# Causal attention's z sums, turns and copies issued up to half a sequence earlier; local attention's turned-probability copy issued ahead of the sum of squares

## What was changed

- Local, VectorE, slots 1 and 3: the copy of the turned probabilities out of bank 7 is issued before the sum of squares instead of behind it.
- Causal, GpSimd: the z sum of sequence s+1 was the first thing in slot 0 of sequence s; now that of sequence s+2 is made in slot 4 of sequence s, behind the normalisation (the first sequence still makes that of s+1 in slot 0).
- Causal, TensorE: turn x2 goes from the middle of slot 3 to the end of slot 2.
- Causal, ScalarE: the copy `high` of the turned x2 (slot 3) and the copy `take_x3` of the turned x3 (slot 7) are issued ahead of the slot's exponentials instead of behind them.

```diff
--- before.py
+++ after.py
@@ -977,10 +977,10 @@
                 ahead = {1: (1, 1), 3: (2, 0)}.get(p)
                 if ahead and not coming(at, ahead[0]):
                     ahead = None
+                if exists(at, p, 2):
+                    take_turned(c - 2)
                 if ahead:
                     sums(l, s + ahead[0], ahead[1])
-                if exists(at, p, 2):
-                    take_turned(c - 2)
                 if p in (0, 2) and coming(at, 1):
                     take_rotated(1 - u, p // 2)
                 if p == 1 and exists(at, 0, 2 * PAIRS):
@@ -1091,6 +1091,7 @@
         bank = M.bank
         block = ctx.enter_context(nc.Block())
         nothing = lambda *a: None
+        nearly = lambda s: isinstance(s, int) and s >= SEQ - 2
 
         def before_start(eng, names):
             for name in names.split():
@@ -1152,9 +1153,11 @@
 
             def slot(s, u, p, first, last, older):
                 g = s * PAIRS + p
-                if p == 0 and not last:
+                if p == 0 and first:
                     sum_z(s + 1)
                 normalise(g, p)
+                if p == 4 and not nearly(s):
+                    sum_z(s + 2)
                 if p == 3 and not last:
                     keep_x2(s + 1, 1 - u)
                 if p == 7 and not first:
@@ -1311,8 +1314,6 @@
                     weigh(s, g - 3, u, p - 3)
                 elif not first:
                     weigh(s - 1, g - 3, 1 - u, p - 3 + PAIRS)
-                if p == 3 and not last:
-                    turn_x2(s + 1, 1 - u)
                 if p == 4 and not first:
                     project_o(s - 1, 1 - u, 0, (S["logits_read"], C + s - 1) if last else (S["v_copied"], C + 4 * s + 5))
                 if p == 6 and not last:
@@ -1327,6 +1328,8 @@
                     turn_prob(g - 2, p - 2 + PAIRS)
                 if p == 0 and not last:
                     turn_z(s + 1, False)
+                if p == 2 and not last:
+                    turn_x2(s + 1, 1 - u)
                 if p == 3 and not last:
                     values(s + 1, 1 - u, 0)
                 if p == 4 and not first:
@@ -1420,15 +1423,15 @@
 
             def slot(s, u, p, first, last, older):
                 g = s * PAIRS + p
+                if p == 3 and not last:
+                    high(s + 1, 1 - u)
+                if p == 7 and not first:
+                    take_x3(s - 1)
                 exponentials(g, p)
                 if p > 2:
                     take_o(s, g - 3, u, p - 3)
                 elif not first:
                     take_o(s - 1, g - 3, 1 - u, p - 3 + PAIRS)
-                if p == 3 and not last:
-                    high(s + 1, 1 - u)
-                if p == 7 and not first:
-                    take_x3(s - 1)
                 if p == 6 and not last:
                     take_values(s + 1, 1 - u, 2)
                 if p == 7 and not last:
```

## What the kernel has to compute

```python
# local attention block, two layers, 8 heads of 64, window 64
q = l2norm(q) * qs;  k = l2norm(k) * ksc
q, k = rotary_xpos(q, k)
o = local_attention(q, k, v)
x = x + o @ wo                      # then a feed-forward part
...
# after it: x = _layernorm(x + block(x))
# causal attention, 16 heads of 64, 256 tokens
q = jnp.einsum('ntc,hdc->nhtd', x, w_q)      # k and v alike
a = jnp.einsum('nhtd,nhsd->nhts', q, k) * scale
a = jnp.where(causal[None, None, :, :], -jnp.inf, a)
a = jax.nn.softmax(a, axis=3)
y = jnp.einsum('nhts,nhsd->nthd', a, v).reshape(n, t, -1)
return y @ w_o                                # x = _layernorm(x + this)
```

## The kernel as it stood

| what | before |
|---|---|
| time, median of 3 (lowest, highest) | 2397.05 us (2393.38, 2398.2) |
| the profiled execution's own time; its span | 2395.64 us; 2393.8 us |
| busy in the span: PE, DVE, ACT, POOL | 1858.2, 1300.5, 1090.3, 992.9 us |
| mean granted TensorE clock, whole span | 0.913 |
| local stage, 340 to 1060 us: PE busy, granted clock | 621.07 of 720 us; 1.00, then 0.96 |
| causal stage, 1300 to 2000 us: PE busy, granted clock | 603.35 of 700 us; 0.93 to 0.98 |
| causal stage, 1300 to 2000 us: DVE, ACT, POOL busy | 402.98, 353.59, 469.13 us |

### Profiler output for the unedited kernel

One profiled execution on the slowest core, in us unless ns is written; L12 is line 12 of the kernel. 1 busy time (PEld: TensorE's weight loads), 2 busy tenths in 40 slices (PEclk: granted clock), 3 DMA queues, 4 the chain that ended last, 5 costly groups with the idle time before them and its releaser, 6 DMA issues. The chain is left out here.

```text
span 2393.8 us, 43204 instructions
## 1 busy us (share of the span) xinstructions
PE 1858.2 (78%) x11618; PEld 1251.0 (52%) x11619; DVE 1300.5 (54%) x3764; ACT 1090.3 (46%) x3565; POOL 992.9 (41%) x1395
## 2 busy tenths in 40 slices
PE   4664888888896888888896888888888887367670
PEld 3543555555533555555534656665666665356660
DVE  4775666666433666666433455556556555344435
ACT  2442556656532666566523444544545453122220
POOL 0001444544201444444403766666666665122234
PEclk8776999999997999999997999999999998688885
DMA  2006990000000000000001000000000000111113
GB/s 103 26 26 80 124 112 0 0 0 0 5 0 10 1 1 0 0 0 0 1 0 75 1 6 6 9 6 6 9 6 6 7 8 10 27 36 34 33 35 105
DMA packets 73592, 54.77 MB, mean 23 GB/s; under 512 B 6640, under 2 KB 69488, under 8 KB 72944
## 3 DMA queue, kind: packets, MB, share of 16 engines
q1 hardware_dynamic: 69104, 44.38, 11.2%
q0 software_dynamic: 4352, 8.95, 1.2%
HBM read 42.27 MB, written 28.48 MB: 30 GB/s over the span
## 5 line engine op out<-in xcount | busy, mean ns | idle before, releaser
L551 POOL TENSOR_TENSOR b_rot<-b_k_unit,b_tables 128x512 f32<-128x512 f32 x64 | 81.7, 1276 | 381.7 <-DVE b_k_unit L916 242.5
L630 PE MATMUL banks<-ident,b_rot 128*128 128x128 f32 x1024 | 148.7, 293 | 64.0 <-DVE b_rot L921 37.4
L806 ACT ACTIVATE b_prob<-banks,b_neg,b_q_scale 128x128 f32<-128x128 f32 x256 | 115.7, 452 | 121.0 <-DVE b_neg L952 121.0
L630 PEld LDWEIGHTS banks<-ident,b_rot 128*128 128x128 f32 x1024 | 118.2, 149 | 95.6 <-issue 55.2
L1959 POOL DMA_INDIRECT expert_answers<-d_y,d_x_row x72 | 69.1, 959 | 224.7 <-ACT d_y L1824 224.0
L1510 DVE TENSOR_REDUCE c_neg<-banks 128x1 f32<-128x128 f32 x256 | 72.4, 283 | 146.3 <-PE banks L1240 130.4
L1271 PE MATMUL banks<-c_prob_t,c_v 128*64 128x256 f32 (+1 forms) x1024 | 116.8, 350 | 32.8 <-issue 32.8
L1150 POOL TENSOR_SCALAR c_prob<-c_prob,c_inv_sum 128x128 f32<-128x128 f32 x128 | 77.4, 605 | 153.8 <-DVE c_inv_sum L1516 153.3
L621 PE MATMUL banks<-b_wqkv,b_h 128*128 x256 | 126.7, 619 | 14.7 <-POOL b_h L546 8.2
L1521 DVE COPY c_prob_t<-banks 128x384 f32<-128x384 f32 x128 | 70.5, 551 | 113.5 <-PE banks L1258 113.0
L808 ACT ACTIVATE b_prob<-banks,b_neg,b_q_scale 128x192 f32<-128x192 f32 x256 | 128.8, 503 | 0.0
(11 more groups left out here) (316 smaller groups left out, 5386.2 us busy)
## 6 DMA issues: line engine op xcount, KB each, us to landing
expert_rows<-in_pad SPq DMA_DIRECT2D x8, 2064.0 KB, 45.1
d_x_row<-expert_rows SPq DMA_DIRECT2D x72, 64.5 KB, 1.8
d_w<-in_d_w SPq DMA_DIRECT2D x2, 2048.0 KB, 10.5
d_back<-expert_answers SPq DMA_DIRECT2D x16, 256.0 KB, 3.5
x_fea<-in_x_fea SPq DMA_DIRECT2D x16, 128.0 KB, 2.2
x_tok<-in_x SPq DMA_DIRECT2D x16, 128.0 KB, 2.2
out_x<-d_res SPq DMA_DIRECT2D x8, 256.0 KB, 2.4
b_wqkv<-in_b_wqkv SPq DMA_DIRECT2D x1, 1536.0 KB, 8.4
```

The costliest lines, as they stand in the source:

```text
L551: nc.gpsimd.tensor_tensor(by_head(rot_k[j][:, 0, :]), by_head(k_unit[:, :]), table(l, 2, j), ALU.mult)
L630: last = mm(bank(b)[:, c * P:(c + 1) * P], src[:, w, c * P:(c + 1) * P], M.ident[:, :], is_transpose=True, start=(w == 0), stop=(w == 1))
L806: a(own_p[:, k, 0:P], bank(b)[:, 0:P], ACT.Exp, bias=own_n[:, k, 0:1], scale=q_scale[u][:, 0, 2 * p + k:2 * p + k + 1], accum_out=own_s[:, ...
```

## Timing with the edit

Change in run time: -3.6%.

| what | before | after |
|---|---|---|
| time, median of 4 (lowest, highest) | 2395.57 us (2393.38, 2398.2) | 2309.77 us (2307.06, 2313.85) |
| ratio after to before, 95% interval | | 0.9641 (0.9629 to 0.9653) |
| span of the profiled execution | 2393.8 us | 2312.0 us |
| busy in the span: PE, DVE | 1858.2, 1300.5 us | 1848.7, 1294.6 us |
| mean granted TensorE clock | 0.913 | 0.908 |

The change makes the kernel 85.8 us faster. The work stays the same and TensorE is busy only 9.5 us less; most of the gain is idle time that TensorE had before. The profiled execution after is the slowest of its four (2313.85 us), so the spans differ by 81.8 us and not by 85.8; the other three had a mean clock of 0.909 to 0.913.

The account below looks back on a forecast made before the run. The prediction took TensorE to bound both stages, busy 86% of either. Its terms, 48 + 10 + 32 = 90 us, took 2397 to 2307 us; with other waits taking over more, the likeliest was 2312 us, range 2285 to 2360.

Parts of the forecast that it names:

- The causal waits would go: Causal stage: TensorE's waits for the z sum (21.8 us), x3 copy (19.8) and low part of x2 (15.5) go, 57 us.
- Some of it would come back: Causal stage: 48 of 57 us taken, as the router waits for last values and the low part follows VectorE work.
- The half-clock stretches behind the z wait would go, 10 us: Causal score matmuls behind the z wait: some slow slots go, about 0.7 us in each of 14 sequences, 10 us.
- The local copy in slot 1 would give 38 us: Local slot 1: the output projection's wait for a copy behind the sum of squares goes, 1.38 us in 28 sequences.
- The local copy in slot 3 would give 11 us: Local slot 3: of the values' weight load wait of 1.3 us, about 0.4 us each is gained, 11 us in all.
- The discount of 17 us on the local part: Local stage: some of the 49 us reappears as waits for rotated keys, so 32 us is taken.
- The way to be slower: Local slots and GpSimd: sum of squares 0.55 us later in 56 slots, z sum delaying normalisation: 2415 us; slower chance 0.04.
- 5 us of general caution: Whole kernel: other waits may take over more, so the likeliest time is 2312 us and not 2307.

## Looking back

### Why the prediction was right in its time and wrong in two of its terms

The main cause of the 85.8 us: TensorE bounds both attention stages, and in nearly every sequence it stood still once in the local stage and three times in the causal one for a result that another engine could have had ready, had it not been listed behind other work. In the profiles TensorE's idle time fell from 157.6 to 127.3 us in the local stage and from 142.6 to 100.4 us in the causal one, that is by 72.5 of the 81.8 us between the two spans. With each part put alone into the kernel before, the saving was 37.2 us (local copy in slot 1), 21.7 us (x3 copy), 17.7 us (z sum) and 15.0 us (x2), and nothing (0.2 us, within noise) for the local copy in slot 3. That makes 91.6 us, against 85.8 for all together. The forecast was 2312 us, and the kernel took 2309.8.

- **The causal waits would go.** Right. A wait of TensorE for the z sum (21.8 us without the first), for the x3 copy (19.8 in the window read, 21.1 in the whole trace) and for the low part of x2 (15.5) were read from the list of waits, and each part alone gave 17.7, 21.7 and 15.0 us. The z part is the least clean: alone, its kernel had 12.0 us more of two older waits (for the q/k copy and, in slot 2, for the turned probabilities), and its causal stage lost 8.7 us of idle and 13.4 us of busy time. The x3 and x2 copies cost nothing at their new place, since ScalarE sat idle ahead of the exponentials: in slot 7 of the kernel before it had waited 2.04 us for the maxima when it began them, with the x3 copy listed behind, and in slot 3, with x2's copy behind, 1.76 us. By the Trainium skill, "PSUM — Partial Sum Buffer", section "Engine vs sequencer instructions", the queues of ScalarE, VectorE and GpSimd are strict first in, first out; the trace agrees, as the x3 copy began 1.86 us after the first exponential (1508.92 against 1507.06 us), though its input had been turned by 1505.13 us.
- **Some of it would come back.** Right in size, wrong in place. The forecast took 48 of 57 us because the route matmul would wait for the last values and the low part of x2 would still be late; neither held (the low part's wait fell from 15.5 to 1.3 us). What grew were the waits for the q/k copy (2.3 to 7.4 us), for the normalised x2 (2.3 to 5.8) and for the turned probabilities in slot 2 (32.8 to 35.5), all three on VectorE, 11.3 us together. The forecast also called TensorE's idle time the waits that the change addresses; in the causal stage they were 57 of 142.6 us.
- **The half-clock stretches behind the z wait would go, 10 us.** This term isn't borne out. It took one timeline for all: there the four score matmuls took 1.07 instead of 0.60 us behind the z wait. But of the 13 such waits in the loop of the kernel before, only 5 had slower score matmuls behind them (0.71 to 1.07 us); behind the other 8 they took 0.60 us or less, as here:

```profile
1471.28 0.43 PE L1209 MATMUL banks<-ident,c_z 128*128 128x128 f32 x2 [1.63 <-POOL c_z L1117]
...
1472.18 0.60 PE L1240 MATMUL banks<-c_qk 64*128 64x256 f32 x4
```

  In other sequences of that kernel the clock fell two slots later, behind a wait of 2.38 us in slot 2 for the turned probabilities (0.63 and 0.52 from 1572 to 1576 us). In the changed kernel, without the z wait, it falls behind this wait, of 2.38 us here too, and the stretch is about twice as long. These are windows of it: the stretch and its length, busy time and count of PE, PEld, DVE, ACT and POOL, then the granted clock:

```profile
1516.00:1518.00 2.00, 0.69 (x6) 0.49 (x5) 1.48 (x9) 0.00 (x0) 0.00 (x0) 1.00 0.00 0
1518.00:1520.00 2.00, 0.93 (x9) 0.70 (x10) 1.94 (x9) 0.33 (x2) 0.74 (x2) 1.00 0.00 0
1520.00:1522.00 2.00, 1.63 (x13) 1.20 (x14) 1.90 (x8) 2.00 (x10) 2.00 (x3) 0.66 0.01 4
1522.00:1524.00 2.00, 2.00 (x11) 0.95 (x9) 1.08 (x6) 0.43 (x2) 0.85 (x3) 0.50 0.00 0
1524.00:1526.00 2.00, 2.00 (x10) 1.65 (x10) 1.36 (x5) 1.06 (x6) 2.00 (x3) 0.50 0.00 0
1526.00:1528.00 2.00, 2.00 (x15) 1.41 (x12) 0.81 (x2) 1.22 (x6) 0.36 (x1) 0.64 0.00 0
```

  TensorE was busy 0.69 and 0.93 of 2 us at full clock, and the half clock came when it was busy again. Over the causal stage the mean clock is 0.92 in both kernels, and TensorE was busy 7.5 us less (630.5 against 638.0). That is no more than the same causal code differs by from kernel to kernel (638.0, 634.5 and 629.1 us), so no gain of the clock can be told from these traces, nor ruled out up to that size. With VectorE's expert choice put behind its copy of the turned probabilities (2336.1 us in all), that long wait became two, 1.44 and 1.80 us long, and the clock was 0.94 and not higher than 0.96 in the causal middle; so it isn't the longest single wait that decides it. What does stays open. The Trainium skill, "TensorE: Matmul & The Clock Gate", section "What's actually happening", names two states of the clock, 1.2 and 2.4 GHz; the windows agree, with 0.50 and 1.00 and mixtures where a window holds both.
- **The local copy in slot 1 would give 38 us.** Right: 37.2 us alone, and in its profile the local stage is 35.6 us shorter.
- **The local copy in slot 3 would give 11 us.** This term failed: alone it gave a ratio of 0.9999. The sum of squares came later (ScalarE waited 0.86 us for it instead of 0.49) and held up ScalarE's roots of it, and behind them its exponentials and its copy of the values, and the wait of 12.8 us became one of 20.7 us, for that copy in the next slot. From the first value matmul to the next turn of probabilities it took 3.67 us before and 3.74 in the changed kernel. The forecast had named this path (roots between two exponentials) but looked for the loss at the rotated keys. In slot 1 the same delay is harmless: ScalarE makes no values' copy there, and with that slot alone no new wait of TensorE appeared.
- **The discount of 17 us on the local part.** The two terms gave 49 us and 32 were taken; the stage became 35.1 us shorter. The discount was right mostly because slot 3 gave nothing, not because of rotated keys, whose wait for this copy even fell from 26.1 to 23.9 us.
- **The way to be slower.** The forecast feared that the later sum of squares would hold up ScalarE, and that the z sum in its new place would delay the normalisation, 2415 us in all. The first happened in slot 3, where it cost as much as was won; the second did not outweigh the gain, as the z sum alone made the kernel 17.7 us faster.

So the close hit rests partly on balance, which is luck: 21 us of terms that did not show (10 of the clock, 11 of slot 3) and 11.3 us of older waits that grew in the causal stage stood against discounts of 9 us on the causal waits, 17 us on the local part and 5 us of general caution.

### What to carry to other kernels

Where one engine bounds a pipeline, list its waits by releaser and ask of each whether the releasing engine sat idle before the instruction listed ahead of it; if so, moving the instruction up costs nothing and the wait is nearly the gain. If that engine was busy instead, as VectorE was in both local slots, the move pays only where the bounding engine doesn't need what is now later: one slot gave 35.6 us in its stage, the other nothing. So follow what is now later through every engine to the next instruction that the bounding engine waits for, and measure from one of its instructions to the next, as with the 3.67 and 3.74 us here. Before a return of the clock is counted on, count behind how many of the waits it is really at half (5 of 13 here), and look whether another wait of the same length stands near, as here.

### What was not expected of the hardware

- The half clock did not take a smaller share of the causal stage when idle time went. TensorE's idle time in the causal stage fell from 142.6 to 100.4 us (length less busy time), and its mean clock stayed at 0.92. The stretches were longer where they came.
- The same causal code ran at different clocks in different kernels. With only local slot 1 changed, the causal middle (1362.5 to 1892.9 us) had a granted clock of 0.98, against 0.96 in the kernel before (1396.3 to 1930 us) and 0.96 with only local slot 3 changed (1397.9 to 1933.4 us), with not one causal instruction moved. From the first turn of z to the first turn of an expert row it took 775.0 us (1242.5 to 2017.5) against 780.6. TensorE was busy 629.1 us in it against 638.0. Each is one profiled execution. A change in an earlier stage can thus be credited with some 5 us that belong to where the clock's stretches happen to fall; that may be a part of the 5.8 us by which the single savings exceed the whole, which is not shown.
